# Four layers of cross attention: maxima over the partitions through TensorE, roots and semaphore clears moved, and the first layer's softmax spread over three engines

**Profile.** One profiled execution on the slowest core, in us unless ns is written; L12 is line 12 of the kernel. 1 busy time (PEld: TensorE's weight loads), 2 busy tenths in 40 slices (PEclk: granted clock), 3 DMA queues, 4 the chain that ended last, 5 costly groups with the idle time before them and its releaser, 6 DMA issues. The chain is left out here.

```text
span 2552.4 us, 26233 instructions; the slowest of 8 cores (2541.1 to 2552.4 us)
## 1 busy us (share of the span) xinstructions
PE 1874.2 (73%) x8460; PEld 759.3 (30%) x8460; DVE 1868.3 (73%) x2667; ACT 1737.3 (68%) x2635; POOL 440.4 (17%) x490
## 2 busy tenths in 40 slices
PE   7889776566665555548889989897336996896696
PEld 4544321111111001111134333345103355323344
DVE  3873379999999999957789998996685112783515
ACT  2225369999999899969999999992683203364202
POOL 1221041211211205000010100101682002211001
PEclk9999998999899999979999999998557998998898
DMA  6102021210211220212212322210206001413000
GB/s 163 41 21 103 8 66 29 54 35 19 54 35 19 54 41 13 37 25 34 43 33 39 58 39 54 36 22 25 82 17 190 1 0 54 77 32 104 16 0 11
DMA packets 58670, 113.96 MB, mean 45 GB/s; under 512 B 11371, under 2 KB 43179, under 8 KB 53515
## 3 DMA queue, kind: packets, MB, share of 16 engines
q1 hardware_dynamic: 57735, 111.47, 19.2%
q10 hardware_dynamic: 800, 0.82, 0.1%
HBM read 78.22 MB, written 26.12 MB: 41 GB/s over the span
## 5 line engine op out<-in xcount | busy, mean ns | idle before, releaser
L1054 DVE TENSOR_REDUCE s1r_ntops<-s1m_ps_rows 128x1 f32<-128x1024 f32 x640 | 726.0, 1211 | 16.9 <-PE s1m_ps_rows L1022 16.9
L1075 ACT ACTIVATE s1m_ps_rows<-s1m_ps_rows,s1r_ntops 128x1024 f32<-128x1024 f32 x640 | 696.4, 1088 | 18.7 <-DVE s1r_ntops L1054 18.7
L1022 PE MATMUL s1m_ps_rows<-s1m_mks,s1m_mqs 128*128 128x512 bf16 x1280 | 396.2, 398 | 299.4 <-ACT s1m_ps_rows L1075 293.4
L1422 ACT ACTIVATE s1a_w<-s1a_ps_keys 128x1024 f32<-128x1024 f32 x640 | 593.6, 1123 | 21.2 <-PE s1a_ps_keys L1333 14.9
L1437 DVE TENSOR_SCALAR s1a_wq<-s1a_w 128x1024 bf16<-128x1024 f32 x640 | 435.9, 706 | 73.8 <-ACT s1a_w L1422 71.6
L1333 PE MATMUL s1a_ps_keys<-s_arena 128*128 128x512 bf16 x1280 | 373.9, 384 | 35.1 <-ACT s1a_w L1422 23.4
L1022 PEld LDWEIGHTS s1m_ps_rows<-s1m_mks,s1m_mqs 128*128 128x128 bf16 x1280 | 77.4, 98 | 619.7 <-ACT s1m_ps_rows L1075 598.9
L1347 PE MATMUL s1a_ps_z<-s1a_wq,s1a_vs 128*32 128x512 bf16 x1280 | 127.6, 389 | 33.5 <-DVE s1a_zs L1443 19.4
L1333 PEld LDWEIGHTS s1a_ps_keys<-s_arena 128*128 128x128 bf16 x1280 | 90.8, 98 | 193.9 <-ACT s1a_w L1422 117.4
L1075 ACT ACTIVATION_READ_ACCUMULATOR s1m_ps_rows<-s1m_ps_rows,s1r_ntops 128x1 f32 x640 | 123.3, 193 | 0.0
L2792 DVE TENSOR_REDUCE s2a_halves<-s2a_ps_m 128x1 f32<-128x512 f32 x160 | 99.4, 682 | 31.6 <-PE s2a_ps_m L2654 31.0
(11 more groups left out here) (333 smaller groups left out, 2853.4 us busy)
## 6 DMA issues: line engine op xcount, KB each, us to landing
s_arena<-ints SPq DMA_DIRECT2D x40, 384.0 KB, 13.7
ints<-s1m_stage SPq DMA_DIRECT2D x12, 768.0 KB, 8.1
s1m_mqs<-ints SPq DMA_DIRECT2D x20, 384.0 KB, 5.4
s1m_mks<-ints SPq DMA_DIRECT2D x20, 384.0 KB, 7.0
s1x_X<-in_x_dram SPq DMA_DIRECT2D x4, 1280.0 KB, 18.2
x<-s1x_X SPq DMA_DIRECT2D x4, 1280.0 KB, 10.2
s_arena<-s1a_zs SPq DMA_DIRECT2D x80, 64.0 KB, 5.5
exps<-k1s_e SPq DMA_DIRECT2D x8, 640.0 KB, 3.0
```

The lines of the kernel that those rows point to most:

```text
L1022: last = nc.tensor.matmul(ps[:, q % RING, c * 512:(c + 1) * 512], qs[n % 2][:, h, t * P:(t + 1) * P], ks[n % 2][:, h, c * 512:(c + 1) * 51 ...
L1054: dve.tensor_reduce(ntops[:, m:m + 1], ps[:, place[m] % RING, :], AX_X, ALU.max, negate=True).then_inc(topped, 1)
L1075: act.activation(ps[:, q % RING, :], ps[:, q % RING, :], ACT.Exp, bias=ntops[:, n:n + 1], accum_out=sums[:, n:n + 1]).then_inc(exped, 1)
L1422: act.activation(w[:, n % 4, :], ps_s[:, n % SB, :], ACT.Exp).then_inc(exped, 1)
```

**Old kernel.**

| | us |
|---|---|
| median time | 2554.64 (2550.58 to 2558.49) |
| span of the profiled execution, slowest core | 2552.4 |
| PE busy | 1874.2 (73%) |
| DVE busy | 1868.3 (73%) |
| ACT busy | 1737.3 (68%) |
| POOL busy | 440.4 (17%) |
| cores' spans in the profiled execution | 2541.1 to 2552.4 |
| granted TensorE clock, mean, die 0 / die 1 | 0.927 / 0.926 |

**Reference program.**

```python
def _L0_xattn_ref(hidden_states, encoder_hidden_states, w_q, w_k, w_v, w_k_dis, w_v_dis, w_out, b_out, n_heads):
    ...
    z_anat = _attend(q, _heads(anat_tok @ w_k, n_heads), _heads(anat_tok @ w_v, n_heads), scale)
    z_dis = _attend(q, _heads(dis_tok @ w_k_dis, n_heads), _heads(dis_tok @ w_v_dis, n_heads), scale)
    z_delta = _attend(q, _heads(delta_tok @ w_k_dis, n_heads), _heads(delta_tok @ w_v_dis, n_heads), scale)
    z = ANAT_GATE * z_anat + DIS_GATE * z_dis + DELTA_SCALE * z_delta
    out = z.transpose(0, 2, 1, 3).reshape(hidden_states.shape[0], -1, DM)
    out = out @ w_out + b_out
    return out + residual
...
# layer 1 rounds its operands by the largest magnitude of a whole tensor
def fq_sym(x, bits=AQ_BITS):
    qmax = 2.0 ** (bits - 1) - 1.0
    delta = jnp.maximum(jnp.max(jnp.abs(x)), 1e-08) / qmax
    ...
def fq_zero(x, bits=W_BITS):
    levels = 2.0 ** bits - 1.0
    delta = jnp.maximum(jnp.max(x), 1e-08) / levels
    ...
# layers 1 and 2: self attention, cross attention and a gated feed-forward,
# each behind a layer norm; layer 3: one more cross attention
```

**Patch.**

- A stage no longer clears its semaphores in a block of its own. They are kept in a list, which GpSimd clears inside two later stages (layer 1's attention and layer 2's attention) and once at the end of the program.
- The square roots and reciprocals for the layer norms are appended to the block before, in place of a block of their own.
- Four of the maxima over the partitions are taken by TensorE and VectorE (`WholeMax`): a transpose of the column, a reduction over the row, a copy, and a transpose back. Two of them also lose their own block.
- In layer 0, ScalarE copies the scores from PSUM to SBUF, VectorE takes the maxima of the copy, and GpSimd subtracts them. The gates are folded into the output matrix. `e` has four buffers in place of two, the transposes run four tiles behind the scores and the output product five, in place of two and three. GpSimd's bias step has a lag of 6, VectorE's statistics too.
- In layer 1's attention the rows of the next batch are loaded one group of heads earlier.

```diff
-        self.nc, self.name, self.ctx, self.sems = nc, name, ExitStack(), []
+        self.nc, self.name, self.ctx, self.signals, self.sems = nc, name, ExitStack(), ExitStack(), []
...
-        s = self.ctx.enter_context(self.nc.semaphore(f"{self.name}_{name}"))
+        s = self.signals.enter_context(self.nc.semaphore(f"{self.name}_{name}"))
         self.sems.append(s)
         return s
 
     def __exit__(self, *e):
-        if e[0] is None:
-            with self.nc.Block() as block:
-                @block.gpsimd
-                def _(pool):
-                    for s in self.sems:
-                        pool.sem_clear(s)
+        self.nc.spent.append((self.signals, self.sems))
         return self.ctx.__exit__(*e)
+
+
+def clear_spent(nc, pool):
+
+    for signals, sems in nc.spent:
+        for s in sems:
+            pool.sem_clear(s)
+        signals.close()
+    nc.spent = []
+
+
+class WholeMax:
+
+
+
+    def __init__(self, nc, st, ps, n, name):
+        self.nc, self.n = nc, n
+        self.top, self.row = st.sb(name + "top", [P, 1]), st.sb(name + "row", [P, P])
+        self.turned, self.spread = st.sem(name + "whole_turned"), st.sem(name + "whole_spread")
+        self.rows, self.result = ps[0:n, 0:P], ps[:, 2 * P:2 * P + n]
+
+    def turn(self, pe, columns):
+        self.nc.tensor.transpose(self.rows, columns, self.nc.ident[:]).then_inc(self.turned, 1)
+
+    def turn_back(self, pe):
+        pe.wait_ge(self.spread, 2)
+        self.nc.tensor.transpose(self.result, self.row[0:self.n, :], self.nc.ident[0:self.n, 0:self.n]).then_inc(self.turned, 1)
+
+    def reduce(self, dve):
+        n = self.n
+        dve.wait_ge(self.turned, 1)
+        dve.tensor_reduce(self.top[0:n, :], self.rows, AX_X, ALU.max).then_inc(self.spread, 1)
+        dve.wait_ge(self.spread, 1)
+        dve.tensor_copy(self.row[0:n, :], self.top[0:n, :].broadcast_to([n, P])).then_inc(self.spread, 1)
+        dve.wait_ge(self.turned, 2)
...
     xT, x3 = arena.sb([P, 2, 2, 2 * P]), arena.sb([P, 2, P])
-    e, peT = arena.sb([P, 2, W]), arena.sb([P, 2, W])
+    EB = 4
+    e, peT = arena.sb([P, EB, W]), arena.sb([P, 2, W])
     summed_x = arena.sb([P, 2, D])
     context = nc.context
     context.place(A, st, arena)
-    top, tot, inv, gated = (st.sb(n, [P, 2, NS]) for n in ("top", "tot", "inv", "gated"))
-    gates = st.sb("gates", [P, NS])
-    ring, ps_t, ps_o = st.ps("ring", [P, 4, 512]), st.ps("ps_t", [P, 512]), st.ps("ps_o", [P, 2, 512])
+    GATES = (0.5, 0.5, 1.0)
+    top, tot, inv = (st.sb(n, [P, 2, NS]) for n in ("top", "tot", "inv"))
+    ring, ps_t, ps_o = st.ps("ring", [P, 4, 512]), st.ps("ps_t", [P, 2, 512]), st.ps("ps_o", [P, 2, 512])
...
-            pipeline(NT, [(bias, 0)])
+
+            def centre(n, k, j):
+                pool.wait_ge(topped, n + 1)
+                s = e[:, n % EB, :].rearrange("p (a k) -> p a k", k=KG0)
+                pool.tensor_tensor(s, s, top[:, j, :].unsqueeze(2).broadcast_to([P, NS, KG0]), ALU.subtract).then_inc(centred, 1)
+            pipeline(NT, [(centre, 0), (bias, 6)])
...
                 if n >= 4:
-                    pe.wait_ge(centred, n - 2 + 2)
+                    pe.wait_ge(s_copied, n - 2)
...
                 pe.wait_ge(weighted, n + 1)
-
-                pe.wait_ge(turn_copied, n + 1)
+                if n >= 2:
+                    pe.wait_ge(turn_copied, n)
                 for g in range(G0):
-                    last = nc.tensor.transpose(ps_t[:, g * P:(g + 1) * P], e[:, j, g * P:(g + 1) * P], nc.ident[:])
+                    last = nc.tensor.transpose(ps_t[:, j, g * P:(g + 1) * P], e[:, n % EB, g * P:(g + 1) * P], nc.ident[:])
                 last.then_inc(turned, 1)
 
...
-            pipeline(NT, [(turn, 2), (scores, 0), (out, 3)])
+            pipeline(NT, [(turn, 4), (scores, 0), (out, 5)])
...
+                    act.activation(vwo[:, b, g, :], bank_of(n)[:, 0:D], ACT.Copy, scale=GATES[g]).then_inc(copied, 1)
                     n += 1
             act.sem_inc(turn_copied, 1)
 
+            def s_copy(n, k, j):
+                act.wait_ge(scored, n + 1)
+                if n >= EB:
+                    act.wait_ge(turned, n - EB + 3)
+                act.activation(e[:, n % EB, :], ps_s[:, n % 4, 0:W], ACT.Copy).then_inc(s_copied, 1)
+
             def exp(n, k, j):
-                act.wait_ge(centred, n + 3)
-                act.activation(e[:, j, :], e[:, j, :], ACT.Exp, scale=float(DH0) ** -0.5).then_inc(exped, 1)
+                act.wait_ge(centred, n + 1)
+                act.activation(e[:, n % EB, :], e[:, n % EB, :], ACT.Exp, scale=float(DH0) ** -0.5).then_inc(exped, 1)
 
             def copy(n, k, j):
                 act.wait_ge(turned, n + 3)
 
                 act.wait_ge(outed, n + 1)
-                act.activation(peT[:, j, :], ps_t[:, 0:W], ACT.Copy).then_inc(turn_copied, 1)
-            pipeline(NT, [(copy, 2), (exp, 0)])
+                act.activation(peT[:, j, :], ps_t[:, j, 0:W], ACT.Copy).then_inc(turn_copied, 1)
+            pipeline(NT, [(copy, 4), (s_copy, 0), (exp, 1)])
+            statistics.roots(act)
...
-            def centre(n, k, j):
-                dve.wait_ge(scored, n + 1)
-                s = ps_s[:, n % 4, 0:W].rearrange("p (a k) -> p a k", k=KG0)
-                dve.tensor_reduce(top[:, j, :], s, AX_X, ALU.max).then_inc(topped, 1)
-                dve.wait_ge(topped, n + 1)
-
-                dve.wait_ge(turned, n + 1)
-                dve.tensor_tensor(e[:, j, :].rearrange("p (a k) -> p a k", k=KG0), s, spread(top[:, j, :]),
-                                  ALU.subtract).then_inc(centred, 1)
+            def largest(n, k, j):
+                dve.wait_ge(s_copied, n + 1)
+                if n >= 2:
+                    dve.wait_ge(centred, n - 1)
+                dve.tensor_reduce(top[:, j, :], e[:, n % EB, :].rearrange("p (a k) -> p a k", k=KG0), AX_X, ALU.max
+                                  ).then_inc(topped, 1)
 
             def weigh(n, k, j):
                 dve.wait_ge(exped, n + 1)
-                ev = e[:, j, :].rearrange("p (a k) -> p a k", k=KG0)
+                ev = e[:, n % EB, :].rearrange("p (a k) -> p a k", k=KG0)
                 dve.tensor_reduce(tot[:, j, :], ev, AX_X, ALU.add).then_inc(totalled, 1)
                 dve.wait_ge(totalled, n + 1)
                 dve.reciprocal(inv[:, j, :], tot[:, j, :]).then_inc(inverted, 1)
                 dve.wait_ge(inverted, n + 1)
-                dve.tensor_tensor(gated[:, j, :], inv[:, j, :], gates[:], ALU.mult).then_inc(gatesd, 1)
-                dve.wait_ge(gatesd, n + 1)
-                dve.tensor_tensor(ev, ev, spread(gated[:, j, :]), ALU.mult).then_inc(weighted, 1)
+                dve.tensor_tensor(ev, ev, spread(inv[:, j, :]), ALU.mult).then_inc(weighted, 1)
...
-                layer_stats(nc, dve, n, stat_made)
-            pipeline(NT, [(weigh, 1), (centre, 0), (add, 3), (stat, 4)])
+                statistics.take(dve, n)
+            pipeline(NT, [(weigh, 2), (largest, 0), (add, 5), (stat, 6)])
+            statistics.invert(dve)
...
-def prepare_norm(nc, st, count):
-
-    rooted = st.sem("rooted")
-    with nc.Block() as block:
-        @block.scalar
-        def _(act):
-            act.activation(nc.rstd[:, 0:count], nc.meanvar[:, 0:count, 1], ACT.Sqrt, bias=nc.eps[:]).then_inc(rooted, 1)
-
-        @block.vector
-        def _(dve):
-            dve.wait_ge(rooted, 1)
-            dve.reciprocal(nc.rstd[:, 0:count], nc.rstd[:, 0:count])
+class Statistics:
+
+
+    def __init__(self, nc, st, count):
+        self.nc, self.count = nc, count
+        self.made, self.gathered, self.rooted = (st.sem("stats_" + s) for s in ("made", "gathered", "rooted"))
+
+    def take(self, dve, n):
+        nc = self.nc
+        dve.bn_stats(nc.stats[:, n, :], nc.X[:, n, :]).then_inc(self.made, 1)
+        dve.wait_ge(self.made, n + 1)
+        dve.bn_aggr(nc.meanvar[:, n, :], nc.stats[:, n, :]).then_inc(self.gathered, 1)
+
+    def roots(self, act):
+        nc, count = self.nc, self.count
+        act.wait_ge(self.gathered, count)
+        act.activation(nc.rstd[:, 0:count], nc.meanvar[:, 0:count, 1], ACT.Sqrt, bias=nc.eps[:]).then_inc(self.rooted, 1)
+
+    def invert(self, dve):
+        nc, count = self.nc, self.count
+        dve.wait_ge(self.rooted, 1)
+        dve.reciprocal(nc.rstd[:, 0:count], nc.rstd[:, 0:count])
...
-            dve.wait_ge(whole, 1)
-            dve.tensor_scalar(delta, all_two[:], 1e-8, 1.0 / QMAX, ALU.max, ALU.mult).then_inc(step, 1)
+            whole.reduce(dve)
+            dve.tensor_scalar(delta, whole.result, 1e-8, 1.0 / QMAX, ALU.max, ALU.mult).then_inc(step, 1)
...
-            pool.wait_ge(step, 5)
-            pool.partition_all_reduce(all_two[:], two[:], P, RMAX).then_inc(whole, 1)
+        @block.tensor
+        def _(pe):
+            pe.wait_ge(step, 5)
+            whole.turn(pe, two[:])
+            whole.turn_back(pe)
...
             gather(0)
+            clear_spent(nc, pool)
```

(102 more changed lines are left out.)

90 lines of the change are left out of this document (26 added, 64 removed).

**Predicted.** The prediction took serial chains between stages, and in layer 0's loop VectorE with TensorE close behind, as the bounds. Its terms, 19 + 2 + 19 + 2.5 - 6, gave about 37 us less: 2517 us, in 2499 to 2532.

**After the run.** Faster: a run takes 2.2% less time than it did.

The changed kernel takes 2497.85 us (median, 2497.16 to 2501.17) where the kernel before takes 2554.06 us (the median of four executions; 2554.64 us was that of the first three). The ratio is 0.978, 95% interval 0.9766 to 0.9795: 56 us less.

The account below looks back on a forecast made before the run.

Parts of the forecast that it names:

- Layer 0's softmax: Layer 0's loop: no gain at 4.3 to 4.5 us per tile, and a longer drain; 6 us lost.
- A longer drain: End of layer 0's loop: the new softmax drains longer, counted within the 6 us lost.
- the circle: In layer 0's loop: statistic waits for GpSimd's bias, bias for subtraction, subtraction for VectorE's maximum; 4.3 to 4.5 us per tile.
- the case that the circle is hidden: Layer 0's loop: TensorE's 3.9 us per tile would set the rate, for about 2500 us; no chance given.
- The maxima: Four maxima over partitions: VectorE's waits, 6.3, 10.5 and 5 to 6 us, fall to about 1.5 us each; 19 us saved.
- the maximum of the probability step: VectorE's 10.5 us wait shrinks until the context weights' load sets the start; about 6 us of the 19 left for it.
- Stage exits and roots: Between stages: 7 us of barriers go, 12 us of clears move beside other work, merged root and maximum blocks add 2.
- The clears of the second half: Stage exits of the second half: their clears only move to the program's end and gain nothing.
- The earlier load: Layer 1's attention: loading the last batch's rows earlier saves about 2.5 us.

**Why the prediction missed the time by 19 us.**

The forecast was 37 us less, 2517 us in 2499 to 2532; the kernel became 56 us faster, 2497.85 us, ratio 0.978 (0.9766 to 0.9795).

The main cause of the gain is that serial chains between the stages became shorter. By the starts of the same instructions in the two traces, the stage exits and merged roots gave 29.8 us and took back 4.2 us at the end, where the second half's clears now stand, and the four maxima gave 23.4 us. Layer 0 gave 5.7 us, and the earlier load of the last batch's rows 2.4 us.

- **Layer 0's softmax, forecast as 6 us lost.** This is the step that failed most. The rate per tile was foreseen: 4.3 to 4.5 us, because VectorE's statistic waits for GpSimd's bias, which stands behind the subtraction. It is 4.31 us, and with the statistics one tile later it fell to 3.76 us, which shows the circle. A longer drain was forecast too, without a size: it is 12.5 us from the end of the last maximum to the last statistic (core 0) in place of 9.2. Missed was the fill. VectorE's first maxima in the kernel before:

```profile
45.64 0.56 DVE L399 TENSOR_REDUCE l_top<-l_ring 128x24 f32<-128x384 f32 x1 [11.40 <-PE l_ring L323]
...
54.83 0.56 DVE L399 TENSOR_REDUCE l_top<-l_ring 128x24 f32<-128x384 f32 x1 [2.40 <-PE l_ring L323]
...
66.76 0.55 DVE L399 TENSOR_REDUCE l_top<-l_ring 128x24 f32<-128x384 f32 x1
```

  and in the changed kernel:

```profile
46.04 1.01 DVE L441 TENSOR_REDUCE l_top<-s_arena 128x24 f32<-128x384 f32 x2 [11.93 <-ACT s_arena L410]
...
56.04 0.55 DVE L441 TENSOR_REDUCE l_top<-s_arena 128x24 f32<-128x384 f32 x1
```

  The last row of each fence is the sixth maximum: 21.1 us after the first, now 10.0 us. The scores of four tiles are ready before the first transpose, and the residuals and statistics, which were in VectorE's way from tile 3, begin at tile 5. That this order is what shortened the fill is read from the two timelines; no run changed the lags alone. Some of it is TensorE's granted clock, in the kernel before from 49 to 54 us:

```profile
core 0: us, PE busy (x) PEld busy (x) DVE busy (x) ACT busy (x) POOL busy (x), PEclk, DMA share, GB/s
49.00:54.00 5.00, 4.87 (x13) 2.68 (x15) 2.70 (x7) 0.90 (x2) 0.00 (x0) 0.66 0.00 1
core 6: us, PE busy (x) PEld busy (x) DVE busy (x) ACT busy (x) POOL busy (x), PEclk, DMA share, GB/s
49.00:54.00 5.00, 3.69 (x15) 2.02 (x15) 3.77 (x10) 0.90 (x2) 0.00 (x0) 1.00 0.04 10
```

  Core 6 alone had 1.00 there, and its fill took 19.4 us; on the seven cores at 0.66 to 0.80 it took 21.1. In the changed kernel all eight had 1.00. So 9.4 us of the 11.1 are there at the same clock, and 1.7 came with the clock. The drain of the changed kernel has the reverse: 14.0 us on the four cores whose clock was 0.60 to 0.72 from 174 to 179 us, and 12.5 on the four at 1.00.

  The forecast had no term for the fill. With the new softmax put alone into the kernel before, the last statistic came 6.65 us earlier and the kernel's end 7.7 us, ratio 0.9939 (0.9898 to 0.9979), so the sign of this term was wrong. The measured 2497.85 us lies near the 2500 us that the forecast gave for the case that the circle is hidden, but not for that reason: the circle is there, and where it was hidden, with the statistics one tile later, the kernel took 2484.7 us.
- **The maxima, forecast as 19 us, measured as 23.4 us.** The sum was near by luck, as two errors met; the maxima of layer 1's self attention gave 5.9 and 4.0 us where about 4 each were meant. The waits of VectorE, 6.3 us and the like, were taken as the whole price of an all-reduce. GpSimd was away for longer. Timeline of the kernel before at the query maximum, and then of the changed kernel:

```profile
1800.02 0.16 DVE L656 RECIPROCAL k_iq<-k_dq 128x1 f32<-128x1 f32 x1
...
1807.32 1.14 POOL L2323 TENSOR_SCALAR k1s_q_scaled<-s_arena,k_iq 128x384 f32<-128x384 f32 x2 [7.53 <-issue]
```

```profile
1768.03 0.16 DVE L2339 RECIPROCAL k_iq<-k_dq 128x1 f32<-128x1 f32 x1
...
1768.29 1.82 POOL L2353 TENSOR_SCALAR k1s_q_scaled<-s_arena,k_iq 128x384 f32<-128x384 f32 x3 [28.33 <-DVE k_iq L2339]
```

  GpSimd's next step is the first of that stage's chain, and it began 7.14 us after its scale was ready, now 0.10 us. An all-reduce put back at this place with no reader made the program end 11.0 us later, and one that fed the maximum 11.9 us, where the forecast had 4.8 us. On the other side, the maximum of the probability step, with VectorE's longest wait of 10.5 us, gave 1.7 us in place of some 6. VectorE's products came 7.1 us sooner after the stage's start, but TensorE stood behind the weights of the later context: it started on them 15.8 us after the stage's first reduction in the kernel before (1908.43 to 1924.27 us), and 16.7 us after it now (1867.06 to 1883.74 us). Timeline of the changed kernel:

```profile
1883.74 2.59 PE L1833 MATMUL k1a_ps_ctx<-ctxT,k1a_ctx_w 128*128 128x64 f32 x12 [13.91 <-DMA k1a_ctx_w<-in_L_Wv_dram]
```

  The forecast named this load as what then sets the start, but left 6 us for this maximum all the same. That the load takes the gain back is read from the traces; no run moved it.
- **Stage exits and roots, forecast as 21 us (19 for the exits, 2 for merged root and maximum blocks), measured as 25.6 us net.** The mechanism was right: one exit had shown 2.87 us, which the forecast split into 0.3 us a barrier and 0.08 us a clear. GpSimd cleared 23 semaphores in 1.60 us in the kernel before, 0.07 us each. Under-sized were the roots, which had at most these 2 us. The table load for the square root, 1.28 us, is now issued ahead of ScalarE's wait for the statistics, and so off the path. With the roots in blocks of their own again each of the five places with roots was 1.51 to 1.55 us longer, 7.7 us in sum. That leaves the exits some 18 us, near the 19 forecast. With clears at every exit the program ended 20 to 26 us later, which is more than that; why stays open.
- **The end of the program.** The clears of the second half move there, as forecast: GpSimd has 95 of them at the end in place of 28, and from the end of the last output add to the end of the program it takes 9.5 us in place of 5.3. The 25.6 us above are net of these 4.2.
- **The earlier load,** forecast as 2.5 us, gave 2.4 us.

The misses of 11.7 us in layer 0, 4.4 us in the maxima and 4.6 us at the junctions point the same way, 20.7 us in sum; 0.6 us of it was lost inside other stages, and the rest is rounding in the forecast, whose terms add up to 36.5 us.

**What to carry to other kernels.**

Price a pipelined loop in three parts, fill, rate and drain: a deeper pipeline with an unchanged rate still won 11 us in the fill (9.4 at the same clock) and gave 3 us back in the drain. Price an operation that may take its engine away from other work by the next instruction of that engine too, not only by who waits for the result. Where an engine's two steps of one iteration stand between two steps of another engine, shift one of them by a tile: here that was worth a further 0.5 us per tile.

**What the runs showed of the hardware.**

- GpSimd needs time on both sides of `partition_all_reduce`, which lasts 0.38 us in the record. A configuration instruction (`MODIFY_POOL_CONFIG`) stands ahead of it, and another ahead of the next arithmetic. In the kernel before, at the query maximum of layer 1's cross attention:

```profile
L661 POOLq MODIFY_POOL_CONFIG  x2: 11/11/11, 1793.6 to 1793.6; - x2
...
L2323 POOLq MODIFY_POOL_CONFIG  x2: 11/11/11, 1800.5 to 1800.6; - x2
```

- Ahead of it: the all-reduce came at 1799.4 us, 5.8 us after the first of these. The Trainium skill's "GPSIMD Engine Reference", in "Instruction dispatch", puts the load of a fresh routine behind such an instruction at about 6 us, and the trace agrees here: over the eight cores it was 5.6 to 5.9 us. At the probability step it was 7.7 to 12.3 us; why stays open.
- Behind it: GpSimd's next arithmetic on tiles began 8.70 and 7.53 us later in two places of the kernel before, and 7.10 and 7.14 us later in the two runs with an all-reduce put back, with nothing that it waited for in the profile. Only the arithmetic came late: behind the all-reduce of the probability step a memset began after 0.98 us, with no configuration instruction ahead of it, and the first arithmetic behind the memsets, which has one, began 9.0 us after it. In the changed kernel no such instruction stands at the query maximum, and GpSimd began 0.10 us after its scale. No run separated the configuration from the all-reduce.
- ScalarE's table load took 1283 ns in each of the ten cases of the two kernels' roots. The Trainium skill's "ScalarE activation tables: per-element evaluation and per-set limits", in "What a function is on this engine", gives the same figure for a switch between two sets of functions. What a table load costs depends on its place: ahead of the wait, it was off the path; behind it, it was 1.28 of the 1.54 us that each root junction grew by.
- In the run of the changed kernel with layer 0's old softmax, TensorE's granted clock in the loop was 1.00, its level of 2.4 GHz, on four cores, and on the other four it averaged lower, 0.81 from 140 to 160 us, with TensorE busy for 19.16 of 20 us there and 18.32 of 20 on a core at 1.00. Layer 0 ended some 16 us later on those four. What started it stays open.
